# GATv2 layers on one core: table preparation and first projection as one stage, pair by pair

## The chip, the cores and the metric

The kernel runs on one core of a Trainium2 chip. The metric is the device time of one execution in microseconds (us). The profile is of one execution and divides its span by engine: PE (TensorE), DVE (VectorE), ACT (ScalarE), POOL (GpSimd) and SP (SyncE, which here only issues DMAs).

## The reference

12,500 nodes with 128 features and 200,000 edges, sorted by destination. Two layers of graph attention (four heads of 32), each followed by a feed-forward network and a normalisation; a last normalisation over the input plus the result.

```python
def gatv2(x, src, dst, wl, bl, wr, br, att, bias):
    xl = (x @ wl + bl).reshape(N, H, C)
    xr = (x @ wr + br).reshape(N, H, C)
    e = jax.nn.leaky_relu(xl[src] + xr[dst], NEG_SLOPE)
    alpha = jnp.einsum('ehc,hc->eh', e, att)
    amax = jax.ops.segment_max(alpha, dst, num_segments=N)
    ex = jnp.exp(alpha - amax[dst])
    denom = jax.ops.segment_sum(ex, dst, num_segments=N)
    a = ex / (denom[dst] + 1e-16)
    out = jax.ops.segment_sum(xl[src] * a[:, :, None], dst, num_segments=N)
    return out.reshape(N, H * C) + bias

h = gatv2(x, src, dst, ...)
h = layer_norm(h + ffn(h, ...), ...)
h = gatv2(h, src, dst, ...)
h = layer_norm(h + ffn(h, ...), ...)
return _layernorm(x + h)
```

## The kernel before, in words

The nodes are padded to 98 tiles of 128 rows, the edges to 1,563 chunks of 128. The kernel runs six stages one after another, with a barrier between two: `prepare`, `project_input`, `edges` (layer 1), `dense`, `edges` (layer 2), `dense`. In each stage every engine has its own program, written out by hand, and semaphores order them; nothing is planned by a compiler.

`prepare` (L134) makes the tables that both edge stages read. An edge stage goes through 1,664 steps; a step is one chunk of edges with one tile of destination nodes, so a chunk that crosses into a new tile is taken twice. Which chunk belongs to a step is a staircase: the number of chunks whose end step lies below the step (L232). DVE counts it for 128 steps at a time over all 1,563 chunks, 13 times. From it follow the tile of each step and the index with which POOL gathers the pairs of source and destination chunks (13 indirect DMAs, L202). The tile numbers are turned by PE, written to memory, read back by all partitions, and become the row offsets (L242 to L249). When the gathers are in, DVE makes node numbers (L257) and flags (L261 to L265) out of them, and PE and DVE in turn transpose the 13 blocks of sources (L282, L271).

`project_input` (L302) computes xl and xr of the first layer. It takes the 98 tiles in 14 batches of seven. SP loads the transposed input of a batch, PE multiplies each tile with the 256 columns of both weights into four PSUM banks (two tiles to a bank), DVE adds the bias out of PSUM into SBUF (L374, which frees the bank), POOL stores the xl half to `xl_table` (L337), and the xr half is split into three bf16 parts whose sum is the fp32 value: ACT makes the high part (L403), DVE the rest (L381), ACT the middle part (L405), DVE the low part (L388). All of this is on 7 x 128 = 896 columns. The loop holds two batches, so each engine goes round it seven times.

`edges` (L408) gathers the xl rows of each step's edges with one indirect DMA on POOL (L522), 16 steps to a group and 104 groups, three groups ahead; PE, ACT and DVE compute scores, maxima and sums behind it.

Of the kernel before, what the change touches and what calls it, by code (L numbers as in the profile page):

```python
# [17 lines left out]
F32 = mybir.dt.float32  # L18
# [54 lines left out]
def build(nc, a, out):  # L73
    top = ExitStack()
    with top:
# [31 lines left out]
        prepare(nc, a, m, flag_rows, node_rows, tile_of_step, tile_offsets)  # L107
        project_input(nc, a, m, xl_table)
# [25 lines left out]
def prepare(nc, a, m, flag_rows, node_rows, tile_of_step, tile_offsets):  # L134

    ctx = ExitStack()
    with ctx:
        def sem(name):
            return ctx.enter_context(nc.semaphore("p_" + name))

        area = Area(m["work"])
        last_dst = area.take(CHUNKS, I32)
        end_tile = area.take(CHUNKS, I32)
        chunk_no = area.take(CHUNKS, I32)
        end_step = area.take(CHUNKS)
        chunk_f = area.take(CHUNKS)
        before = area.take(CHUNKS)
# [8 lines left out]
        prep2 = area.at  # L156

        area2 = Area(m["work"])
        area2.at = prep2
        tiles_b = area.take(STEPS)  # L160
        trow = area.take(2 * (STEPS + 1), I32)
        pair_i = m["sums"][:, 0:2 * STEPS].bitcast(I32)
        pair_w = pair_i.rearrange("p (k w e) -> p k w e", k=SB, w=2)
        src_f = m["sums"][:, 2 * STEPS:3 * STEPS]
        dst_f = m["sums"][:, 3 * STEPS:4 * STEPS]
        nodes = m["sums"][:, 4 * STEPS:5 * STEPS].bitcast(BF16)[:, 0:STEPS]
        flags = m["sums"][:, 5 * STEPS:6 * STEPS + STEPS].bitcast(BF16)[:, 0:2 * STEPS]
        ps = [ctx.enter_context(nc.psum_tensor(f"p_ps{i}", [P, 512], F32)) for i in range(2)]

        loaded, iotas, stair = sem("loaded"), sem("iotas"), sem("stair")  # L170
        ident0, gathered, tiles_out, tiles_in = sem("ident0"), sem("gathered"), sem("tiles_out"), sem("tiles_in")
        turned, moved, rows_out, flags_out, v = sem("turned"), sem("moved"), sem("rows_out"), sem("flags_out"), sem("v")
        tables, tT, tC = sem("tables"), sem("tT"), sem("tC")
        block = ctx.enter_context(nc.Block())

        @block.sync
        def _(sp):
            sp.dma_start(last_dst, a["last_dst"].partition_broadcast(P)).then_inc(loaded, 16)
            sp.wait_ge(tC, 1)
            sp.dma_start(tile_of_step, tcol[0:SB, :]).then_inc(tiles_out, 16)  # L180
            sp.wait_ge(tiles_out, 16)
            sp.dma_start(tiles_b, tile_of_step.rearrange("k p -> (k p)").partition_broadcast(P)).then_inc(tiles_in, 16)
            sp.wait_ge(rows_out, 1)
            sp.dma_start(tile_offsets.rearrange("a b -> (a b)").partition_broadcast(1), trow[0:1, :]).then_inc(flags_out, 16)
            sp.wait_ge(tables, 1)
            sp.dma_start(flag_rows.rearrange("(k p) f -> p k f", p=P),
                         flags.rearrange("p (k f) -> p k f", k=SB)).then_inc(flags_out, 16)
            sp.dma_start(node_rows.rearrange("(k p) e -> p k e", p=P),
                         nodes.rearrange("p (k e) -> p k e", k=SB)).then_inc(flags_out, 16)
            sp.wait_ge(flags_out, 48)  # L190

        @block.gpsimd
        def _(pool):
            nc.gpsimd.iota(chunk_no, pattern=[[1, CHUNKS]], base=0, channel_multiplier=0).then_inc(iotas, 1)
            nc.gpsimd.iota(step_i, pattern=[[P, SB]], base=0, channel_multiplier=1).then_inc(iotas, 1)
# [9 lines left out]
            pool.wait_ge(gathered, 16 * SB)  # L205

        @block.vector
        def _(dve):
            n = [0]

# [1009 lines left out]
```

## Time and profile before

| What | us |
|---|---|
| Median of three runs | 5123.08 (5121.67 to 5127.96) |
| The profiled execution, its time | 5116.49 |
| Its span | 5114.8 |
| PE, PE weight load, DVE, ACT, POOL busy | 4082.9, 3245.2, 3282.4, 1720.0, 3476.2 |

How to read the rows: times are us from the start of the span unless marked ns. A row of the timeline has the start, the duration, the engine, the line, the operation, output and input by name, shapes and types, the number of instructions merged, and in brackets how long the engine stood idle before and who released it. A row of a group has the busy time in all and the mean of one in ns, then the idle time before them. A row of a stretch has its bounds, its length, the busy time of PE, PE weight load, DVE, ACT and POOL each with a count of instructions, the clock granted to PE as a share of 2.4 GHz, the share of the DMA engines and GB/s. SPq and the like are an engine's issue queue.

### The profile page before, as it was taken

Reading aid. Unit: us, or ns where it says so; the run is one execution under the profiler, and the core shown is the slowest. Engines: PE = TensorE matmul, PEld = TensorE weight load, DVE = VectorE, ACT = ScalarE, POOL = GpSimd, SP = SyncE. Lnnn points to the kernel's source line nnn. Section 1 sums busy time; section 2 is a strip of 40 time slices with the busy share of each in tenths; the row PEclk is TensorE's granted clock in tenths of the full one; section 3 lists DMA queues with packets and bytes.
Section 4 is the critical chain, followed back from the end, with each engine's and each line's share of the span. In section 5 each row is a group of like instructions: output and inputs, shape, how many; then the busy total and the mean of one; then the engine's idle time right before and its main releaser. Section 6 shows DMA issues by size and latency. Waiting matters only on the chain. (4 is left out here: it accounts for less than half of the span.)

```text
span 5114.8 us, 151061 instructions
## 1 busy us (share of the span) xinstructions
PE 4082.9 (80%) x46396; PEld 3245.2 (63%) x46396; DVE 3282.4 (64%) x10737; ACT 1720.0 (34%) x3302; POOL 3476.2 (68%) x3462
## 2 busy tenths in 40 slices
PE   3688888888888888887868888888888888888686
PEld 2566666666666666665656666666666666666565
DVE  6566666666666666665765666666666666666588
ACT  1333333333333333332323333333333333333243
POOL 1677777777777777772347777777777777777421
PEclk9789989899989999998988998999899999989899
DMA  3322222222222222220012222222222222222211
GB/s 104 102 80 78 83 79 79 79 82 79 79 79 79 83 79 80 78 74 20 18 42 75 83 80 79 80 79 83 79 79 80 79 83 79 80 80 79 61 44 50
DMA packets 218192, 382.13 MB, mean 75 GB/s; under 512 B 64798, under 2 KB 133803, under 8 KB 217963
## 3 DMA queue, kind: packets, MB, share of 16 engines
q0 software_dynamic: 108912, 226.44, 17.1%
q1 hardware_dynamic: 109052, 153.49, 9.0%
q14 instruction: 188, 1.54, 0.1%
q8 instruction: 40, 0.66, 0.1%
HBM read 359.12 MB, written 20.57 MB: 74 GB/s over the span
## 5 line engine op out<-in xcount | busy, mean ns | idle before, releaser
L522 POOL DMA_INDIRECT work<-xl_table,work x3328 | 3266.9, 982 | 1020.2 <-issue 1002.5
L556 PE MATMUL e_z<-ident,work 128*128 128x128 f32 x3328 | 1124.6, 338 | 455.7 <-issue 330.6
L558 PE MATMUL e_z<-work,xr 128*128 128x128 bf16 x9984 | 1393.3, 255 | 0.0
L789 DVE TENSOR_TENSOR sums<-sums,e_o 128x132 f32 x3328 | 962.8, 289 | 508.5 <-PE e_o L583 203.9
L583 PE MATMUL e_o<-work 128*128 128x132 f32 x6656 | 1077.7, 295 | 185.3 <-DVE sums L789 109.7
L558 PEld LDWEIGHTS e_z<-work,xr 128*128 x9984 | 1080.9, 116 | 174.1 <-issue 0.7
L583 PEld LDWEIGHTS e_o<-work 128*128 128x128 f32 x6656 | 845.1, 190 | 393.0 <-DVE sums L789 378.2
L658 ACT ACTIVATE work<-e_z 128x512 f32<-128x512 f32 x832 | 496.8, 597 | 1624.3 <-PE e_z L558 1447.1
L556 PEld LDWEIGHTS e_z<-ident,work 128*128 128x128 f32 x3328 | 561.6, 169 | 562.7 <-issue 483.6
L570 PE MATMUL e_scores<-work,att 128*32 128x128 f32 x13312 | 563.0, 289 | 0.1
L733 DVE TENSOR_REDUCE work<-e_small 128x80 f32<-128x240 f32 x208 | 84.8, 408 | 745.2 <-PE e_small L608 676.0
L781 DVE TENSOR_TENSOR work<-work 128x512 f32<-128x512 f32 x832 | 554.2, 686 | 0.0
L659 ACT ACTIVATE work<-e_z 128x512 f32<-128x512 f32 x832 | 492.5, 592 | 0.0
L650 ACT CAST work<-e_t 128x1024 f32<-128x1024 bf16 x416 | 421.1, 1012 | 30.5 <-PE e_t L542 13.4
L680 ACT COPY work<-e_scores 128x128 f32<-128x128 f32 x208 | 55.1, 265 | 1020.5 <-DVE work L806 1020.5
L570 PEld LDWEIGHTS e_scores<-work,att 128*32 128x32 f32 x13312 | 328.9, 113 | 65.5 <-issue 3.5
L542 PE MATMUL e_t<-ident,work 128*128 128x128 bf16 x3328 | 261.4, 222 | 0.0
L542 PEld LDWEIGHTS e_t<-ident,work 128*128 128x128 bf16 x3328 | 189.8, 99 | 86.2 <-issue 86.0
L1010 PE MATMUL d_y<-work 128*128 128x128 f32 x1568 | 206.6, 295 | 13.9 <-ACT work L1066 13.9
L1010 PEld LDWEIGHTS d_y<-work 128*128 128x128 f32 x1568 | 200.4, 210 | 25.9 <-ACT work L1066 16.6
L702 DVE TENSOR_SCALAR work<-work,node 128x1024 bf16<-128x1024 bf16 x416 | 206.2, 497 | 0.0
L1066 ACT ACTIVATE work<-d_u,work 128x512 f32<-128x512 f32 (+1 forms) x224 | 142.0, 634 | 139.6 <-PE d_u L1000 133.9
(122 smaller groups left out, 3510.8 us busy)
## 6 DMA issues: line engine op xcount, KB each, us to landing
work<-node_rows SPq DMA_DIRECT2D x208, 512.0 KB
work<-xl_table,work POOLq DMA_INDIRECT x3328
work<-flag_rows SPq DMA_DIRECT2D x832, 16.0 KB
work<-in_xT SPq DMA_DIRECT2D x14, 448.0 KB, 3.5
xl_table<-work POOLq DMA_DIRECT2D x14, 448.0 KB, 3.3
xl_table<-work SPq DMA_DIRECT2D x14, 448.0 KB, 3.0
work<-in_x SPq DMA_DIRECT2D x14, 448.0 KB, 4.1
out<-work SPq DMA_DIRECT2D x14, 448.0 KB, 3.0
```

The lines of the kernel that those rows point to most:

```text
L522: nc.gpsimd.indirect_dma_start(out=xg[b][:, s, 0:D], out_offset=None, in_=xl_table, in_offset=bass.IndirectOffsetOnAxis(ap=idx[b][:, s:s + ...
L542: i = nc.tensor.transpose(t_ps[:, k * P:(k + 1) * P], selT[b][:, half * (G // 2) + k, :], ident16[:, :])
L556: nc.tensor.matmul(zs, xg[b][:, s, 0:D], ident[:, :], is_transpose=True, start=True, stop=False)
L558: last_i = nc.tensor.matmul(zs, m["xr3"][:, bass.ds(tiles[s] + i * D, D)], selT[b][:, s, :], start=False, stop=(i == 2))
L570: i = nc.tensor.matmul(score_ps[32 * k:32 * (k + 1), 0:P], m["att"][:, ATT - Q * R - R * q:ATT - R * q], z[q % 2][part][:, k * P:(k + 1) * P],
L583: i = nc.tensor.matmul(o_ps[(b * (G // 2) + p) % 3][:, (s % 2) * W:(s % 2 + 1) * W], sel32[b][:, s, :], xg[b][:, s, :], start=True, stop=True)
L650: nc.scalar.copy(sel32[b][:, half * (G // 2):(half + 1) * (G // 2), :], t_ps[:, :].rearrange("p (s n) -> p s n", n=P)).then_inc(sel32_made, 1)
L658: nc.scalar.activation(z[q % 2][0], z_ps[q % 2][:, :], ACT.Copy, scale=SLOPE).then_inc(z_parted, 1)
L659: nc.scalar.activation(z[q % 2][1], z_ps[q % 2][:, :], ACT.Relu, scale=1.0 - SLOPE).then_inc(z_parted, 1)
L781: nc.vector.tensor_tensor(x4, x4, part[:, :, D:W].unsqueeze(3).to_broadcast([P, Q, H, C]), ALU.mult).then_inc(messages, 1)
L789: nc.vector.tensor_tensor(to, to, o_ps[(c * (G // 2) + s // 2) % 3][:, (s % 2) * W:(s % 2 + 1) * W], ALU.add).then_inc(folded, 1)
L1010: i = nc.tensor.matmul(y_ps[n][:, at], u[n][:, f, at], w2[:, f, :], start=(f == 0), stop=(f == FB - 1))
```

## The change

`prepare` and `project_input` become one stage, `begin`. The tiles are taken in 49 pairs, one PSUM bank to a pair and six banks in turn, in straight-line code without loops. PE puts the bias into the bank before the product: the bias is split into three bf16 rows on partitions 0, 32 and 64, and a matmul with ones adds them. ACT copies the xl half out of PSUM into one of six buffers and casts the xr half to the high part, DVE takes the rest straight out of PSUM (which frees the bank), and middle and low parts follow one and two pairs later. SP loads the input in seven pieces of 14 tiles and does all the stores, one for each pair. The work of the tables lies between the pairs at fixed places: the tile column at pair 4, the offsets at 14, the tables at 22, the sources from 31 to 43. A count of the staircase goes over the 256 chunks around the steps, with the number of chunks before them added. The memset of the offsets' row covers two columns instead of 3,330, two conversions of the end steps are gone, and the two conversions of the gathered pairs are one in place.

```diff
@@ build
-        prepare(nc, a, m, flag_rows, node_rows, tile_of_step, tile_offsets)
-        project_input(nc, a, m, xl_table)
+        begin(nc, a, m, xl_table, flag_rows, node_rows, tile_of_step, tile_offsets)
@@ begin (in place of prepare and project_input)
+        PAIRS = TILES // 2
+        LOAD = 7
+        BANKS = 6
+        STAGED = 6
+        RESTS = 4
+        WIDE = 2 * D
+        xT = [area.take(LOAD * 2 * P) for _ in range(3)]
+        staged = [area.take(WIDE) for _ in range(STAGED)]
+        rest = [area.take(WIDE) for _ in range(RESTS)]
...
+        TURN_TILES, TURN_SRC, CAST = 6, 30, 22
+        def bank(n, which):
+            return ps[n % BANKS][:, :].rearrange("p (t w d) -> p t w d", t=2, w=2)[:, :, which, :]
 
         @block.sync
+            def load(k):
+                wait(sp, made, (k - 2) * LOAD)
+                sp.dma_start(xT[k % 3], a["xT"][:, k * LOAD * 2 * P:(k + 1) * LOAD * 2 * P]).then_inc(x_in[k % 3], 16)
+            sp.dma_start(end_tile, a["last_dst"].partition_broadcast(P)).then_inc(last_in, 16)
...
+            load(0)
+            load(1)
...
+            for n in range(PAIRS):
+                if n == 4:
+                    sp.wait_ge(tile_kept, 1)
+                    sp.dma_start(tile_of_step, tcol[0:SB, :]).then_inc(tiles_out, 16)
+                    sp.wait_ge(tiles_out, 16)
+                    sp.dma_start(tiles_b, tile_of_step.rearrange("k p -> (k p)").partition_broadcast(P)
+                                 ).then_inc(tiles_in, 16)
+                if n == 16:
+                    sp.wait_ge(offsets_made, 1)
...
+                if n == 40:
+                    sp.wait_ge(tables, 1)
...
+                if n % LOAD == 0 and n // LOAD + 2 < PAIRS // LOAD:
+                    load(n // LOAD + 2)
+                sp.wait_ge(xl_kept, n + 1)
+                sp.dma_start(xl_table[n * 2 * P:(n + 1) * 2 * P, :].rearrange("(t p) d -> p t d", p=P),
+                             halves(staged[n % STAGED])).then_inc(stored[n % STAGED], 16)
 
         @block.tensor
+            for n in range(PAIRS):
+                k, j = n // LOAD, n % LOAD
+                if j == 0:
+                    pe.wait_ge(x_in[k % 3], 16 * (k // 3 + 1))
+                wait(pe, rest_made, n - BANKS + 1)
+                for t in range(2):
+                    at_ps = ps[n % BANKS][:, t * WIDE:(t + 1) * WIDE]
+                    nc.tensor.matmul(at_ps, ones, bias3, start=True, stop=False)
+                    i = nc.tensor.matmul(at_ps, xT[k % 3][:, (2 * j + t) * P:(2 * j + t + 1) * P], m["wproj"][:, :],
+                                         start=False, stop=True)
+                i.then_inc(made, 1)
+                if n == TURN_TILES:
+                    pe.wait_ge(stair, 1)
+                    nc.tensor.transpose(turn_ps[0][0:SB, 0:P], tile_of, m["ident"][:, :]).then_inc(tile_turned, 1)
+                if n == TURN_SRC:
+                    pe.wait_ge(cast, 1)
+                    pe.wait_ge(tile_kept, 1)
+                if TURN_SRC <= n < TURN_SRC + SB:
+                    s = n - TURN_SRC
+                    wait(pe, src_kept, s - 1)
+                    nc.tensor.transpose(turn_ps[s % 2][:, 0:P], pair_w[:, s, 0, :], m["ident"][:, :]).then_inc(turned, 1)
 
         @block.scalar
+            def part_mid(n):
+                act.wait_ge(rest_made, n + 1)
+                nc.scalar.copy(x3[:, 2 * n:2 * n + 2, 1, :], halves(rest[n % RESTS])).then_inc(mid, 1)
+            for n in range(PAIRS):
+                act.wait_ge(made, n + 1)
+                wait(act, stored[n % STAGED], 16 * (n // STAGED))
+                nc.scalar.copy(halves(staged[n % STAGED]), bank(n, 0)).then_inc(xl_kept, 1)
+                nc.scalar.copy(x3[:, 2 * n:2 * n + 2, 0, :], bank(n, 1)).then_inc(hi, 1)
+                if n:
+                    part_mid(n - 1)
 
         @block.vector
+            def part_rest(n):
+                dve.wait_ge(hi, n + 1)
+                wait(dve, low, n - RESTS + 1)
+                nc.vector.tensor_tensor(halves(rest[n % RESTS]), bank(n, 1), x3[:, 2 * n:2 * n + 2, 0, :],
+                                        ALU.subtract).then_inc(rest_made, 1)
+            def part_low(n):
+                dve.wait_ge(mid, n + 1)
+                nc.vector.tensor_tensor(x3[:, 2 * n:2 * n + 2, 2, :], halves(rest[n % RESTS]),
+                                        x3[:, 2 * n:2 * n + 2, 1, :], ALU.subtract).then_inc(low, 1)
...
+            link(nc.vector.tensor_copy(bias_part[0], bias))
+            link(nc.vector.tensor_tensor(bias_rest, bias, bias_part[0], ALU.subtract))
+            link(nc.vector.tensor_copy(bias_part[1], bias_rest))
+            link(nc.vector.tensor_tensor(bias_part[2], bias_rest, bias_part[1], ALU.subtract))
+            for i in range(2):
+                link(nc.vector.tensor_copy(bias3[32 * i:32 * i + 1, :], bias_part[i][32 * i:32 * i + 1, :]))
+            nc.vector.tensor_copy(bias3[64:65, :], bias_part[2][64:65, :]).then_inc(bias_made, 1)
 
             for k in range(SB):
-                link(nc.vector.tensor_scalar(before, end_step, step_no[:, k:k + 1], None, ALU.is_lt, ALU.add,
-                                             accum_out=chunk_of[:, k:k + 1]))
+                lo, up = max(0, (k - 1) * P), min(CHUNKS, (k + 1) * P)
+                link(nc.vector.tensor_scalar(below[:, 0:up - lo], end_step[:, lo:up], step_no[:, k:k + 1], float(lo),
+                                             ALU.is_lt, ALU.add, accum_out=chunk_of[:, k:k + 1]))
...
+            for n in range(PAIRS):
+                part_rest(n)
+                if n >= 2:
+                    part_low(n - 2)
+                if n == TURN_TILES - 2:
+                    keep_tiles()
+                if n == 14:
+                    make_offsets()
+                if n == CAST:
+                    make_tables()
+                if TURN_SRC + 1 <= n < TURN_SRC + 1 + SB:
+                    keep_src(n - TURN_SRC - 1)
```

## Rows read from the trace of the kernel before

**Rows 1.** The page, its first line

```profile
span 5114.8 us, 151061 instructions
```

**Rows 2.** Busy time by stretch: the two stages that are merged

```profile
0.00:73.00 73.00, 4.95 (x14) 2.39 (x14) 52.39 (x81) 0.00 (x0) 16.76 (x21) 1.00 0.20 64
73.00:158.00 85.00, 53.62 (x196) 42.69 (x196) 59.41 (x84) 35.24 (x35) 13.22 (x15) 0.89 0.46 154
```

**Rows 3.** Groups of POOL's instructions, 160 to 2400 and 2660 to 4800 us

```profile
L522 POOL DMA_INDIRECT work<-xl_table,work x1664 | 1629.8, 979 | 511.9 <-issue 502.3 <-ACT work L644 5.1 <-PE e_o L583 4.6
...
L522 POOL DMA_INDIRECT work<-xl_table,work x1655 | 1628.4, 984 | 505.5 <-issue 497.4 <-PE e_o L583 6.7 <-ACT work L644 1.4
```

**Rows 4.** Timeline: a gather of the preparation, the projection's end, the first edge gather

```profile
42.46 2.20 POOL L202 DMA_INDIRECT sums<-in_pair_chunks,work  x1 [0.30 <-issue]
...
156.93 1.09 DVE L388 TENSOR_TENSOR xr<-work,xr 128x896 bf16<-128x896 f32 x1 [1.09 <-ACT xr L405]
...
160.19 1.03 POOL L522 DMA_INDIRECT work<-xl_table,work  x1 [5.10 <-ACT work L644]
```

**Rows 5.** Timeline of DVE in the preparation, and four bias adds of the projection

```profile
4.30 0.97 DVE L225 CAST work<-work 128x1563 f32<-128x1563 int32 x1
...
7.33 1.79 DVE L229 TENSOR_TENSOR work<-work 128x1563 f32<-128x1563 f32 x1
...
34.26 0.18 DVE L237 CAST work<-work 128x13 int32<-128x13 f32 x1
...
90.36 2.21 DVE L374 TENSOR_TENSOR work<-i_ps,bproj 128x512 f32<-128x512 f32 x4
```

**Rows 6.** Groups of instructions by line and shape

```profile
L232 DVE TENSOR_SCALAR_CACHE_REDUCE work<-work 128x1563 f32<-128x1563 f32 x13 | 23.9, 1841 | 0.5
...
L374 DVE TENSOR_TENSOR work<-i_ps,bproj 128x256 f32<-128x256 f32 x14 | 5.8, 415 | 0.0
...
L680 ACT COPY work<-e_scores 128x128 f32<-128x128 f32 x208 | 55.1, 265 | 1020.5 <-DVE work L806 1020.5
...
L405 ACT CAST xr<-work 128x896 f32 x14 | 13.1, 938 | 19.0 <-DVE work L381 19.0
...
L353 PE MATMUL i_ps<-wproj,work 128*128 128x256 f32 x196 | 53.6, 438 | 23.8 <-DVE work L374 15.1 <-DMA work<-in_xT 8.7
...
L271 DVE CAST srcs<-p_ps 128x128 int16<-128x128 f32 x13 | 3.3, 292 | 2.8 <-PE p_ps L282 2.8
```

**Rows 7.** Timeline of ACT: two instructions back to back

```profile
175.69 0.60 ACT L658 ACTIVATE work<-e_z 128x512 f32<-128x512 f32 x1 [16.15 <-PE e_z L558]
176.18 0.59 ACT L659 ACTIVATE work<-e_z 128x512 f32<-128x512 f32 x1
```

**Rows 8.** Timeline of PE in the projection: four matmuls in a row

```profile
85.53 1.03 PE L353 MATMUL i_ps<-wproj,work 128*128 128x256 f32 x4
```

**Rows 9.** Busy time by stretch: offsets, tables, four microseconds of the projection

```profile
41.85:50.33 8.48, 0.00 (x0) 0.00 (x0) 7.59 (x6) 0.00 (x0) 6.96 (x6) 1.00 0.28 88
54.75:66.34 11.59, 0.00 (x0) 0.00 (x0) 10.76 (x21) 0.00 (x0) 0.00 (x0) 1.00 0.00 0
...
102.00:106.00 4.00, 4.00 (x13) 3.21 (x12) 3.77 (x6) 1.86 (x2) 0.93 (x1) 0.57 0.36 143
```

**Rows 10.** Timeline of the preparation: SP, DVE and PE

```profile
35.30 0.39 SPq L180 DMA_DIRECT2D tile_of_step<-work  x1
...
36.65 0.35 SPq L182 DMA_DIRECT2D work<-tile_of_step  x1
...
45.21 2.83 DVE L247 MEMSET work<- 1x3330 int32 x1 [0.75 <-DVE resets L245]
...
54.75 1.89 DVE L253 CAST sums<-sums 128x1664 f32<-128x1664 int32 x1 [4.41 <-DMA sums<-in_pair_chunks,work]
...
67.38 0.69 PE L282 MATMUL p_ps<-ident,sums 128*128 128x128 f32 x2 [0.17 <-DVE srcs L271]
```

**Rows 11.** DMA issues, 0 to 160 us: count, KB each, median us to landing

```profile
work<-in_xT SPq DMA_DIRECT2D x14, 448.0 KB, 3.5
xl_table<-work POOLq DMA_DIRECT2D x14, 448.0 KB, 3.3
work<-tile_of_step SPq DMA_DIRECT2D x1, 832.0 KB, 5.1
```

More of the change, by code:

```diff
@@ L167, in prepare @@
[L167 to L173, printed above, removed]
@@ L174, in prepare, with spare @@
-        block = ctx.enter_context(nc.Block())
+        ones = area.take(P, BF16)
+        bias_part = [area.take(WIDE, BF16) for _ in range(3)]
+        bias_rest = area.take(WIDE)
+        bias3 = area.take(WIDE, BF16)
+        at = [0]
+        def spare(columns, dt=F32):
+            v = m["sums"][:, at[0]:at[0] + columns]
+            at[0] += columns
+            return v if dt == F32 else v.bitcast(dt)
+        pair_i = spare(2 * STEPS, I32)
+        pair_f = m["sums"][:, 0:2 * STEPS]
+        pair_w = pair_f.rearrange("p (k w e) -> p k w e", k=SB, w=2)
@@ new lines, in begin @@
+        stair, tile_turned, tile_kept = sem("stair"), sem("tile_turned"), sem("tile_kept")
+        tiles_out, tiles_in, gathered = sem("tiles_out"), sem("tiles_in"), sem("gathered")
+        offsets_made, tables, tables_out, cast = sem("offsets_made"), sem("tables"), sem("tables_out"), sem("cast")
+        turned, src_kept, v = sem("turned"), sem("src_kept"), sem("v")
+        bias_made, made, xl_kept, hi, rest_made, mid, low = (
+            sem(s) for s in ("bias_made", "made", "xl_kept", "hi", "rest_made", "mid", "low"))
@@ L192, in _ @@
+            for b in range(STAGED):
+                sp.wait_ge(stored[b], 16 * len(range(b, PAIRS, STAGED)))
+            sp.wait_ge(att_in, 16 * H)
+            sp.wait_ge(tables_out, 48)
         @block.gpsimd
@@ L263, in _ @@
-            link(nc.vector.memset(f4[:, :, 0, 0:1], 1.0))
-            link(nc.vector.memset(f4[:, :, 1, P - 1:P], 1.0))
-            nc.vector.tensor_scalar(f4[:, :, 0, :], f4[:, :, 0, :], RESET, None, ALU.mult).then_inc(tables, 1)
-            nc.vector.tensor_copy(src_f[:, 0:1], src_f[:, 0:1]).then_inc(turned, 1)
-            for k in range(SB):
-                dve.wait_ge(moved, k + 1)
-                c = slice(k * P, (k + 1) * P)
-                nc.vector.tensor_copy(m["srcs"][:, c], ps[k % 2][:, 0:P]).then_inc(turned, 1)
@@ L273, in _ @@
[L273 to L282 removed]
+            dve.wait_ge(ident0, 2)
@@ L285, in load_projection, with load_att @@
+            part_low(PAIRS - 2)
+            part_low(PAIRS - 1)
+def load_att(sp, a, m, layer, sem):
+    for h in range(H):
+        sp.dma_start(m["att"][h * C:(h + 1) * C, ATT - Q * R + h:ATT - Q * R + h + 1],
+                     a[f"c{layer}_att"][h * C:(h + 1) * C, :]).then_inc(sem, 16)
 def load_projection(sp, a, m, layer, sem):
```

254 lines of the change are left out of this document (83 added, 171 removed).

## The prediction

> **What bounds the kernel now.** I read the page first: the span is 5114.8 us [rows 1]; the profiled execution took 5116.5 us, 6.6 below the median of 5123.1. Then the busy time by stage: the two stages that the change merges fill 0 to 158 us, table preparation 73 us and first projection 85 us. In the first DVE is busy 52 of 73 us and TensorE 5; in the second no engine is above 59 of 85 [rows 2]. Everything behind, some 4,957 us, keeps its code. Its larger part, the two edge stages, goes at the pace of POOL's gathers: 1,664 in a layer, 1,630 us busy plus 512 us of nearly pure issue, 1.287 us each [rows 3]. So what is saved ahead of the first gather moves the end one for one. It stands at 160.19 us, 2.2 behind the end of the projection's last subtraction [rows 4]; I look only for the moment at which the merged stage ends, 158.0 now.
>
> Preparation is a chain on DVE. The sum of tile and chunk numbers is made at 7.33, then 13 counts over 1,563 columns take 1.84 each and a little between them, and the index is ready at 34.44 [rows 5, 6]. The projection is a chain too: DVE adds bias out of PSUM, ACT and DVE take turns on 896 columns, and PE can't go on before DVE is back: 14 batches, some 5 us each.
>
> **Start of the merged stage.** Two conversions of 0.97 us fall away (the row at 4.30 is one) [rows 5]; but the last destinations are known to be there only at 5.3, so I put the end steps at 8.0, not at 7.2. New in front of the counts are seven bias instructions of 256 or fewer columns. The 256-column add takes 0.415 [rows 6]: 2.9 if all cost that, 1.5 if half; two are such adds, I take 2.6: PE may start at 10.6. A count shrinks by 1,307 columns at 1.09 ns (1.84 at 1,563 against 0.415 at 256), to about 0.48, with 0.04 behind it; two are shorter still: 6.5 for 13. Four small instructions as before, 0.8: the index stands at 18.0 in place of 34.4, **16 us** sooner. Five small initialisations moved behind it are 1.0. DVE takes the first pair at **19.0**. POOL's 13 gathers start 16 us earlier and end near 38, hidden until DVE's pair 22.
>
> **Pace of a pair.** ACT has three instructions on 256 columns. From 0.265 for 128 columns and 0.59 for 512, a PSUM read of 256 is 0.37; from 0.938 for 896 an SBUF one is 0.40 [rows 6, 7]. Back to back they overlap by 0.1: the one of 0.60 is followed after 0.49 [rows 7]. With all overlaps 0.85 a pair, with each lost to a wait 1.15; I take **0.90**. DVE: two of 0.415, each less 0.08 of overlap (four adds, three of 0.68 and one of 0.415, take 2.21 together) [rows 5], 0.67. PE: an fp32 product is recorded as two matmuls (196 for 98 tiles) [rows 6], at 2.4 GHz 0.22 apart (four in 1.03, the last with its drain) [rows 8], so 0.87 a pair; two bf16 bias matmuls lie between nothing and 0.43 together, I take half: **1.1** at 2.4 GHz, 2.2 at 1.2 GHz. PE is thus slower than ACT, but has a start: from 10.6 to 19 it fills its six banks, even if it starts at the low level. ACT has 29 pairs to go to pair 31 at its own pace, fed from the banks and from what PE makes while DVE does tables: 19.5 + 26.1 = 45.6.
>
> **What DVE's other work adds.** DVE is one pair behind ACT; while DVE does tables ACT gets 1.2 us further and stops, and PE stops once six banks are full.
> - Offsets, at pair 14: 8.48 us before, less a memset of 2.83 over 3,330 columns that shrinks to two [rows 9, 10]: 5.7, less 1.2: **4.5**.
> - Tables, at pair 22: 11.59 before, with two strided conversions of 1.89 that become one contiguous one over 3,328 columns [rows 9, 10]. At the rate of the contiguous 0.97 [rows 5] it is 2.0, at the strided one 3.7. I take the first, the nearer pattern: 9.9, less 1.2: **8.7**.
> - The tile column's copy at pair 4 waits for nothing: PE's pair 6 needs only DVE's first rest.
> - Turning the sources, pairs 31 to 43: PE's transpose behind pair n waits for the copy in DVE's iteration n-1, and PE's pair n+1 is queued behind that transpose. So PE's lead is gone. Loop: hand-over 0.17 [rows 10], transpose 0.07, pair 1.1 with 0.16 of drain, ACT's two 0.64, DVE's two 0.67, its copy 0.29 [rows 6], hand-overs 0.2: 3.3 us for two iterations, 1.65 each at 2.4 GHz, 2.2 at 1.2. The granted clock of the projection was 0.89 in the mean and 0.57 in the stretch where PE had just paused [rows 2, 9]; I take 1.8, for 12 pairs **21.6**. Then five pairs at PE's 1.1, **5.5**.
>
> **What SP's queue adds.** Its 49 stores, five loads of 917 KB and the table transfers stand in one queue; at 0.4 an issue that is 20 us of 70. At pair 4 SP waits until the tile write is back (1.35 before, from 35.30 to 36.65), and then loads 832 KB, landed in 5.1 [rows 10, 11]. The stores of pairs 4 and 5 are behind that, and ACT needs pair 4's buffer for pair 10, near 27; it is free between 27 and 30. 0 to 3 us, I take **1.5**. Later loads hold a store up 2 to 3 us, less than the 5.4 that six buffers last. Before, stores went over POOL's queue, loads over SP's, and each landed in 3.3 to 3.5 us [rows 11]. The Trainium skill (DMA: Bandwidth & Descriptors, "Queues, rings and completion order") says that a DMA engine alternates between queue rows but takes each ring in order. By that the upper end would come, and the sum be 1.5 longer; no row of this trace shows a small store behind a large load.
>
> Sum: 45.6 + 4.5 + 8.7 + 21.6 + 5.5 + 1.5 = 87.4 for ACT's last pair. Its store needs 0.4 to issue and some 2.3 to land (448 KB needed 3.3); DVE's tail is shorter. End **90**, in place of 158: **68 us** less, 5048.5 against the profiled execution, 5123.1 - 68 = **5055** as a median. ACT's seven table loads of the old loop become one, under DVE's counts.
>
> **Rivals.**
> - *TensorE low throughout.* 49 pairs at 2.2 from 10.6 are 118, all of DVE's tables beneath them, end near 121: **5086**. For: 0.57 in the row [rows 9]. Against: the new stage gives PE more to do per microsecond, and only the table holes (8 us without a matmul at most) are longer than before. The Trainium skill (TensorE: Matmul & The Clock Gate, "A second HAM failure mode: psum-queue depth-cycling") warns that going round PSUM banks with short idle times makes the clock swing between its levels; swinging is what this trace has, being always low is not. Chance 0.06.
> - *Hand-overs set the pace everywhere*, as in the turning stretch: 1.6 for all pairs to 31, 0.7 above my pace, times 29, 20 us more: **5075**. For: a pair passes PE, ACT, DVE, ACT, DVE. Against: six banks and four rests lie between. 0.13.
> - *Fewer stalls*: pace 0.85, turning at 1.5, no store stall: 1.5 + 3.6 + 1.5 less, and 1.5 where tables run beside ACT: **5047**. 0.10.
> - *Slower: the edge stages lose the gather pace.* A gather of the preparation took 2.20 us, not about 1, while DVE had its long two-input instruction beside it [rows 4]. If the new timing lets DVE strike one more gather in 40 for 1.2 us, 3,328 gathers lose 100 us: **5155**. From one in 58 on, 0.021 us each, the gain is gone. Against: both layers go at 1.287 and 1.289 [rows 3], though they start at different moments. 0.02.
> - *Merged but one behind the other* (a wait whose order I misread keeps pairs until the tables are done): only the counts' 16, the memset's 2.8 and the old table loads' 9 are won, **5095**. 0.03.
>
> **How the numbers follow.** The main case has 0.63. Its bounds: ACT's pace -1.5 to +7, conversion +1.7, turning -2 to +5, store 1.5 either way, loads ahead of later stores +3, PE's bias matmuls -1 to +3, the start 1, the median 3 either way; not all at once, so 5044 to 5068 is its own range. With the hand-over rival and a part of the low clock the range is **5042 to 5084**. A measurement tells about 0.2%, 10 us, from no change. Faster by more 0.96, within it 0.01, slower by more 0.03 (the gather rival, and what I do not see).
>
> **What the profile after should show.** First gather of the edge stage near 92 us; index at 18; counts of about 0.48; ACT's starts 0.9 apart per pair up to pair 31 but for holes of 4.5 and 8.7; then pairs at 1.8; gathers at 1.287. It is wrong if pairs take over 1.3 outside the turning stretch, if ACT stands over 5 us for a store, or if a layer's length changes by more than 10 us.

## The result, and the profile after

The changed kernel takes **5049.02 us** (median of four runs, 5046.05 to 5050.82); the kernel before, with one run more than above, 5124.72 (5121.67 to 5127.96). The ratio is **0.9852**, 95% interval 0.9835 to 0.9869: 1.5% faster. The forecast was 5055 in a range of 5042 to 5084.

The page of the changed kernel, its first line and the busy times:

```profile
span 5047.7 us, 151093 instructions
PE 4091.3 (81%) x46494; PEld 3245.9 (64%) x46494; DVE 3245.9 (64%) x10756; ACT 1732.3 (34%) x3415; POOL 3456.2 (68%) x3448
```

The span is 67.1 us shorter [rows 1]. Busy time says little of that: DVE lost 36.5 us, PE gained 8.4. The timeline of POOL at the first gather, and of DVE at the start and the end of the merged stage, says where it went:

```profile
17.82 0.17 DVE L382 CAST work<-work 128x13 int32<-128x13 f32 x1
18.86 0.76 DVE L316 TENSOR_TENSOR work<-b_ps,xr 128x256 f32<-128x256 f32 x2
...
67.65 0.42 DVE L316 TENSOR_TENSOR work<-b_ps,xr 128x256 f32<-128x256 f32 x1
...
91.94 0.42 DVE L316 TENSOR_TENSOR work<-b_ps,xr 128x256 f32<-128x256 f32 x1 [0.33 <-ACT xr L298]
92.28 1.08 DVE L321 TENSOR_TENSOR xr<-work,xr 128x256 bf16<-128x256 f32 x3
...
94.91 0.96 POOL L542 DMA_INDIRECT work<-xl_table,work  x1 [60.32 <-ACT work L664]
```

The stage ends at 93.36 and the first gather starts at 94.91, 65.3 us sooner than at 160.19 [rows 4]. POOL's groups of the two edge layers (93 to 2,350 us and 2,600 to 4,800 us), with idle time behind the bar, answer to [rows 3]:

```profile
L542 POOL DMA_INDIRECT work<-xl_table,work x1664 | 1637.4, 984 | 566.9 <-issue 502.3 <-ACT work L664 60.3 <-PE e_o L603 4.3
...
L542 POOL DMA_INDIRECT work<-xl_table,work x1664 | 1624.8, 976 | 508.0 <-issue 505.4 <-ACT work L664 1.4 <-PE e_o L603 1.2
```

The mean gather takes 984 and 976 ns where it took 979 and 984; the 60.3 behind ACT is the merged stage itself. Between these two executions layer 1 is 7.3 us longer (2143.9 against 2136.6 from its first gather to its last), and layer 2 is 12.6 us shorter. Layer 2 as a stretch, before and then after:

```profile
2667.93:4811.91 2143.98, 1759.19 (x21632) 1409.52 (x21633) 1344.11 (x4606) 737.08 (x1444) 1637.10 (x1664) 0.90 0.28 80
```

```profile
2610.71:4742.12 2131.41, 1753.85 (x21642) 1403.19 (x21643) 1353.09 (x4609) 738.29 (x1444) 1624.77 (x1664) 0.91 0.29 81
```

The last experiment below comes back to this. The groups of the merged stage (0 to 94 us), the costs of a pair among them:

```profile
L274 PE MATMUL b_ps<-wproj,work 128*128 128x256 f32 x196 | 61.7, 417 | 0.0
...
L292 ACT CAST xr<-work 128x256 bf16<-128x256 f32 x49 | 21.7, 442 | 16.2 <-DVE work L316 16.2
L316 DVE TENSOR_TENSOR work<-b_ps,xr 128x256 f32<-128x256 f32 x49 | 20.6, 422 | 20.9 <-ACT xr L298 18.9
...
L297 ACT COPY work<-b_ps 128x256 f32<-128x256 f32 x49 | 19.4, 397 | 30.1 <-PE b_ps L274 20.5 <-DMA xl_table<-work 8.8
...
L377 DVE TENSOR_SCALAR_CACHE_REDUCE work<-work 128x256 f32<-128x256 f32 x11 | 5.3, 480 | 0.4
```

L297 is ACT's copy of the xl half, the first instruction of a pair, and so the place where ACT waits for a bank and for its buffer. **8.8 us of it are waits for stores**, for which the forecast had 1.5. ACT's timeline has them one by one, with the two holes that DVE's tables make:

```profile
31.64 0.37 ACT L297 COPY work<-b_ps 128x256 f32<-128x256 f32 x1 [5.10 <-DMA xl_table<-work]
...
33.69 0.37 ACT L297 COPY work<-b_ps 128x256 f32<-128x256 f32 x1 [1.09 <-DMA xl_table<-work]
...
38.13 0.37 ACT L297 COPY work<-b_ps 128x256 f32<-128x256 f32 x1 [2.64 <-DMA xl_table<-work]
...
45.58 0.41 ACT L292 CAST xr<-work 128x256 bf16<-128x256 f32 x1 [4.24 <-DVE work L316]
...
61.55 0.41 ACT L292 CAST xr<-work 128x256 bf16<-128x256 f32 x1 [8.27 <-DVE work L316]
```

The first three are pairs 10, 11 and 13, which need the buffers of pairs 4, 5 and 7. SP's issues, and three of the stretches in question with the one behind them (columns as before; the last two are the DMA share and GB/s), show what stood around those stores:

```profile
25.08 0.35 SPq L223 DMA_DIRECT2D sums<-tile_of_step  x1
25.48 1.54 SPq L238 DMA_DIRECT2D xl_table<-work  x3
27.07 0.80 SPq L207 DMA_DIRECT2D work<-in_xT  x1
27.91 11.00 SPq L238 DMA_DIRECT2D xl_table<-work  x7
```

```profile
28.00:30.00 2.00, 2.00 (x13) 1.43 (x12) 0.00 (x0) 0.00 (x0) 1.39 (x3) 1.00 0.97 270
30.00:32.00 2.00, 1.17 (x7) 0.62 (x5) 0.00 (x0) 0.36 (x2) 1.70 (x2) 1.00 1.13 393
...
36.00:38.00 2.00, 1.20 (x7) 0.65 (x5) 0.00 (x0) 0.00 (x0) 0.00 (x0) 1.00 1.01 339
38.00:40.00 2.00, 0.70 (x5) 0.56 (x6) 1.09 (x3) 1.87 (x7) 0.00 (x0) 1.00 0.32 98
```

The store of pair 4 is issued right behind the 832 KB load of the tile numbers and lets ACT go 6.2 us later (25.48 to 31.64); that of pair 7 is issued right behind an 896 KB input load, and lets ACT go 10.2 later (27.91 to 38.13). From 26 to 38 us the 16 DMA engines are full (a share of 0.96 to 1.13). The DMA issues of the stage put the two beside the median of their kind (columns: count, KB each, median us from issue to landing):

```profile
work<-in_xT SPq DMA_DIRECT2D x7, 896.0 KB, 7.3
xl_table<-work SPq DMA_DIRECT2D x49, 128.0 KB, 2.2
```

### The profile page after: what moved, and what is told of

The parts are those of the page before. It is cut to its first block and busy times, and to the rows that moved or that the text cites. A ratio compares the mean times of both kernels' runs of the same rounds, so it can differ in the third digit from the quotient of the medians.

```text
span 5047.7 us, 151093 instructions
## 1 busy us (share of the span) xinstructions
PE 4091.3 (81%) x46494; PEld 3245.9 (64%) x46494; DVE 3245.9 (64%) x10756; ACT 1732.3 (34%) x3415; POOL 3456.2 (68%) x3448
## 5 line engine op out<-in xcount | busy, mean ns | idle before, releaser
L578 PEld LDWEIGHTS e_z<-work,xr 128*128 x9984 | 1069.4, 114 | 174.5 <-issue 0.7
```

The costliest lines, as they stand in the source:

```text
L578: last_i = nc.tensor.matmul(zs, m["xr3"][:, bass.ds(tiles[s] + i * D, D)], selT[b][:, s, :], start=False, stop=(i == 2))
```

## The experiments

Each changes the kernel after; each edit stands ahead of its numbers. The merged stage moves the end one for one, so I compare the start of the first gather (94.91 above), with the time beside it. Two questions were open: what makes the stores late (what is ahead of them in SP's one queue, or that all engines are full whatever the order), and whether the terms of the sum (counts, tables, turning, bias) have the sizes that the forecast gave them.

**The kernel after once more**, as the measure of the others.

> The changed kernel itself, beside the next ones on the same chip. First edge gather within 0.7 us of 94.91, ACT's waits for stores again 8 to 10 us (if they are set by where the loads and gathers lie, and not by chance), time 1.2 to 1.6% below the kernel before.

5051.48 us (5045.3 to 5055.6), ratio 0.9847 (0.9834 to 0.9861). First gather at 95.82, 0.9 later than in the first profile where I had expected 0.7 at most; store waits 5.32, 1.02 and 2.72: they belong to the kernel, not to one execution.

**Twelve buffers for the stores.**

```diff
-        STAGED = 6
+        STAGED = 12
```

> Twelve buffers for the xl halves in place of six. After the change ACT stands 8.8 us for stores between 26 and 39 us (3 waits, the longest 5.1), and the first edge gather is at 94.91 us. Theory A (each late store stands behind an 832 or 896 KB load in SP's own ring, for one landing): with twelve buffers ACT needs the store of pair 4 only for pair 16, some 5 us later plus the offsets' hole, so these waits fall under 2 us and the first gather comes at 86 to 88. Rival B (all sixteen DMA engines are full from 26 to 38 us, 340 to 420 GB/s, and stores can't keep up however many buffers there are): over 4 us of ACT's waits stay, first gather after 90. Rival C (TensorE, 1.09 us a pair, is what ACT would wait for instead): ACT's wait moves to PE, first gather after 91.

The group of ACT's copy:

```profile
L297 ACT COPY work<-b_ps 128x256 f32<-128x256 f32 x49 | 19.9, 405 | 21.1 <-PE b_ps L274 20.1
```

No wait for a store is left, and the first gather is at 86.10, 8.8 us sooner than 94.91: the whole of the waits, given back nowhere. The time of the one run is 5045.74. The stores themselves are not faster (4.8 us in the median to landing, where it was 2.2). This prices the stall; it doesn't say what makes the stores late.

**Big loads on ACT's queue**, the tile numbers and input loads 3 to 6.

```diff
@@ sync
-                    sp.wait_ge(tiles_out, 16)
-                    sp.dma_start(tiles_b, ...).then_inc(tiles_in, 16)
...
-                if n % LOAD == 0 and n // LOAD + 2 < PAIRS // LOAD:
-                    load(n // LOAD + 2)
+                if n == 0:
+                    load(2)
@@ scalar, behind part_mid(n - 1)
+                if n == 6:
+                    act.wait_ge(tiles_out, 16)
+                    act.dma_start(tiles_b, ...).then_inc(tiles_in, 16)
+                if n % LOAD == 0 and n and n // LOAD + 2 < PAIRS // LOAD:
+                    k = n // LOAD + 2
+                    act.wait_ge(made, (k - 2) * LOAD)
+                    act.dma_start(xT[k % 3], ...).then_inc(x_in[k % 3], 16)
```

> The 832 KB load of the tile numbers and the input loads from the fourth on are issued from ACT's queue; the stores stay on SP's, six buffers as before. Theory A (ring order in SP's queue makes the stores late): ACT's waits for stores fall from 8.8 to under 2 us though the same bytes move, less some 2 us that ACT spends on five issues; first gather at 87 to 90 in place of 94.91. Rival B (the DMA engines are full, whatever the queue): waits for stores stay at 5 us or more, first gather at 94 or later.

The two waits of ACT for a DMA:

```profile
25.86 0.37 ACT L294 COPY work<-b_ps 128x256 f32<-128x256 f32 x1 [1.66 <-DMA tile_of_step<-work]
...
36.64 0.37 ACT L294 COPY work<-b_ps 128x256 f32<-128x256 f32 x1 [5.58 <-DMA xl_table<-work]
```

First gather at 94.33, 5051.22 us: nothing won. The waits for stores 4 and 5 are gone, but these stores were issued at 23.6 and 24.1, ahead of the load of the tile numbers (25.4) and no longer behind it, so they say little about the queue. Store 7 does: it was issued at 26.25, right after load 3 as before, but with nothing large in its own queue. The view of that one store, from issue to landing, in the kernel after and then here:

```profile
DMA to landing us min/median/max: 10.1/10.1/10.1
```

```profile
DMA to landing us min/median/max: 10.3/10.3/10.3
```

It is as late as before, and ACT, which comes to it sooner, stands 5.58 us for it in place of 2.64. So this store is late without a load ahead of it in its queue. The Trainium skill (DMA: Bandwidth & Descriptors, "Queues, rings and completion order") has the engine alternate between queue rows but take each ring in order. The early stores don't test that here, since they left before the load; store 7 shows that a row of its own didn't free a store while the engines were full.

**Input loads six pairs later.**

```diff
-                if n % LOAD == 0 and n // LOAD + 2 < PAIRS // LOAD:
+                if n == 0:
+                    load(2)
+                if n > LOAD and n % LOAD == 6 and n // LOAD + 2 < PAIRS // LOAD:
                     load(n // LOAD + 2)
```

> The input loads from the fourth on are issued six pairs later (load 3 behind the store of pair 12, not of pair 6); six buffers, all on SP's queue as in the changed kernel. Moving loads and tile numbers to ACT's queue had left 7.3 us of ACT's waits, so the order in one ring is not the cause, the full DMA engines are. Theory B (the sum of bytes in the stretch sets it): 917 KB less at some 380 GB/s are 2.4 us less, waits of 5.5 to 7 in place of 8.8, first gather 2 to 3 us earlier. Rival A (each wait belongs to one load right ahead of the store): the third wait (2.6 us, the first store behind load 3) goes and the first of 5.1, behind the tile numbers, stays to 0.3 us.

First gather at 92.50 (5051.09 us). Of the three waits 5.54 and 0.81 stay (the two behind the tile numbers' load) and store 7's is gone with load 3: 6.4 in place of 8.8. That fits order and full engines alike.

**POOL's 13 gathers behind the first 15 pairs.**

```diff
             pool.wait_ge(stair, 1)
+            pool.wait_ge(xl_kept, 15)
```

> POOL's 13 gathers wait until ACT has kept 15 pairs, so that their 1.7 MB are out of the stretch in which stores are late; nothing else is moved. Theory B (full engines): about 1 MB less among the tile numbers, load 3 and the stores, ACT's waits for stores fall by 2.5 us or more, to 6 or less. If the gathers' many short packets take more than their share of bytes, to under 3. Rival A (the big load ahead of the store alone): the waits stay at 8 to 9. The gathers land later than pair 22 needs them (16.4 us from about 31), so DVE waits for them by some 5 us and the first gather says little; the waits for stores decide.

ACT's waits for stores:

```profile
30.25 0.37 ACT L298 COPY work<-b_ps 128x256 f32<-128x256 f32 x1 [3.53 <-DMA xl_table<-work]
...
32.62 0.37 ACT L298 COPY work<-b_ps 128x256 f32<-128x256 f32 x1 [0.57 <-DMA xl_table<-work]
...
35.00 0.37 ACT L298 COPY work<-b_ps 128x256 f32<-128x256 f32 x1 [1.43 <-DMA xl_table<-work]
```

The gathers stand in POOL's queue, never ahead of a store in SP's, and yet all three waits shrink without them, 5.5 in place of 8.8. The load of the tile numbers lands in 5.3 us in place of 5.7, store 7 in 7.9 in place of 10.1. So 3.3 us of the stall come from the gathers' traffic on the shared engines. (The first gather comes later, at 102.40: DVE's tables now wait 10.38 us for the late gathers. This run is read for the store waits alone.)

**PE's transposes of the sources three pairs later**, DVE's copies where they were.

```diff
-        TURN_TILES, TURN_SRC, CAST = 6, 30, 22
+        TURN_TILES, TURN_SRC, CAST, LEAD = 6, 30, 22, 3
@@ tensor
-                if TURN_SRC <= n < TURN_SRC + SB:
-                    s = n - TURN_SRC
+                if TURN_SRC + LEAD <= n < TURN_SRC + LEAD + SB:
+                    s = n - TURN_SRC - LEAD
```

> PE's 13 transposes of the sources stand three pairs later in its program; DVE's copies where they were. So PE no longer waits for DVE's copy of the iteration before. Theory A (the order in PE's queue takes away its lead and makes a loop of two iterations): the 12 intervals of DVE in the turning stretch fall from 1.57 to PE's own 1.2 (1.09 and a transpose), first gather 4 to 5 us earlier, near 90.4. Rival B (the hand-overs PE, ACT, DVE set the pace there in any case): 1.5 or more, first gather within 1 us of 94.91.

DVE's iterations in the turning stretch:

```profile
69.84 0.41 DVE L316 TENSOR_TENSOR work<-b_ps,xr 128x256 f32<-128x256 f32 x1
...
71.04 0.41 DVE L316 TENSOR_TENSOR work<-b_ps,xr 128x256 f32<-128x256 f32 x1
```

1.20 apart, where they were 1.95 and 1.2 in turn. First gather at 90.90 (5051.22 us), 4.0 us sooner. The lost lead is real: in the kernel after, PE's next pairs are queued behind a transpose that waits for DVE's copy. The time of this one run doesn't show the 4 us, which is less than its runs differ by; the experiment that adds it to the buffers, further below, does.

**The count over all 1,563 chunks.**

```diff
-        below = area.take(2 * P)
+        below = area.take(CHUNKS)
-                lo, up = max(0, (k - 1) * P), min(CHUNKS, (k + 1) * P)
+                lo, up = 0, CHUNKS
```

> The counts go over all 1,563 chunks again, everything else as after the change. Theory A (no pair passes before DVE has finished the counts, so they are wholly on the path): 13 counts of 1.88 in place of 0.52, index at 35.6 in place of 18.0, first gather 17 to 18 us later, near 112.5, time near 5067. Rival B (PE's six banks and ACT's work ahead hide a part): under 12 us later. Rival C (the later start takes the stores out of the full DMA stretch, since gathers and loads lie otherwise): 17.6 less up to 8.8.

The group of the counts:

```profile
L377 DVE TENSOR_SCALAR_CACHE_REDUCE work<-work 128x1563 f32<-128x1563 f32 x13 | 23.9, 1841 | 0.5
```

First gather at 114.15, 19.2 us later, of which 18.1 are the index (36.13 against 18.00). 5068.79 us (5065.45 to 5074.51), ratio 0.9876 (0.986 to 0.9893). The short count makes 19.2 of the 65.3 us by which the first gather came forward, over a quarter. The store waits stay at 8.8, 18 us later with the rest: they go with what the stretch holds, whenever it comes. (Of the 1.1 us above the index's 18.1, which I had not expected, 0.7 are in the tables' hole, 8.98.)

**No bias matmuls.** This kernel leaves the bias out, so its xl and xr are not those of the reference.

```diff
-                    nc.tensor.matmul(at_ps, ones, bias3, start=True, stop=False)
                     i = nc.tensor.matmul(at_ps, xT[...], m["wproj"][:, :],
-                                         start=False, stop=True)
+                                         start=True, stop=True)
```

> PE's bias matmuls are left out, so xl and xr of layer 1 lack their bias; DVE's preparation of the bias stays. A pair costs PE 0.87 in place of 1.09 us. Theory A (PE matters only in the turning stretch and for the last five pairs): 0.11 less for each of 12 intervals and 0.2 for each of the five, first gather 2 to 3 us earlier than 94.91. Rival B (PE is hidden everywhere): under 0.7 us. Rival C (PE sets the pace of the whole stage): 8 us or more.

First gather at 91.27 (5040.31 us, one run), 3.6 us sooner, more than the 2 to 3 I expected. Iterations of the turning stretch are 1.46, the last pairs 0.86 apart, so without them ACT's pace sets the last five and not PE's. Of the 3.6 us, 1.3 are in the turning stretch and 1.1 in the last five pairs; 1.7 come from shorter waits for stores (7.1 us), and the tables' hole is 0.8 longer. In the kernel after, each bias matmul takes 0.11 us (16.77 to 16.88), 0.22 a pair, which is the middle value of the forecast.

**Tables first, then the pairs** (DVE's and PE's table work ahead of pair 0, SP's loads and waits moved to match).

```diff
@@ vector
+            keep_tiles()
+            make_offsets()
+            make_tables()
+            for k in range(SB):
+                keep_src(k)
             for n in range(PAIRS):
...
-                if n == TURN_TILES - 2:
-                    keep_tiles()
-                if n == 14:
-                    make_offsets()
-                if n == CAST:
-                    make_tables()
-                if TURN_SRC + 1 <= n < TURN_SRC + 1 + SB:
-                    keep_src(n - TURN_SRC - 1)
```

> The same stage with the tables wholly ahead of the pairs: tile column, offsets, tables and sources first, then 49 pairs with nothing between. Theory A (what the merging hides is the wait for the gathers and DVE's tables behind PE's matmuls): gathers in at 38, tables to 47.6, sources to 53.2, then 49 pairs at PE's 1.09 and a slow start, 56 us, and a tail of 3: first gather near 112.5, 17.6 us later than 94.91; no wait for stores above 1 us, since tile load and gathers are over. Rival B (DVE's tables stood on the path in the merged stage just as well, so that merging hid little): within 6 us of 94.91. Rival C (pairs go at ACT's 0.85): first gather near 101.

DVE's timeline, where the tables wait for the gathers and where the pairs begin:

```profile
38.39 1.89 DVE L341 CAST sums<-sums 128x3328 f32<-128x3328 int32 x1 [6.96 <-DMA sums<-in_pair_chunks,work]
...
55.94 0.42 DVE L316 TENSOR_TENSOR work<-b_ps,xr 128x256 f32<-128x256 f32 x1 [2.52 <-ACT xr L298]
```

First gather at 111.81, 16.9 us later; 5071.18 us (5067.11 to 5072.45), ratio 0.9882 (0.9867 to 0.9897). Laying the tables between the pairs is worth those 17 us, net of the stores: ACT waits 1.5 us for them here, not 8.8. The other 48 are there with the stages one behind the other: they come from the start and from the loop of pairs, 49 at PE's 1.09 and so 53 us, where the old projection took 85 [rows 2].

**Twelve buffers and the later transposes together.**

```diff
-        STAGED = 6
+        STAGED = 12
...
-        TURN_TILES, TURN_SRC, CAST = 6, 30, 22
+        TURN_TILES, TURN_SRC, CAST, LEAD = 6, 30, 22, 3
```

> Twelve buffers and the transposes three pairs later, together. Alone they brought the first gather from 94.91 to 86.10 and 90.90. Theory A (two separate holes, and TensorE's 49 pairs of 1.09 with their slow start, about 70 us, not yet the bound): they add up, first gather at 81.5 to 83, time 12 to 13 us below the changed kernel. Rival B (TensorE becomes the bound once both are gone, as its lead is used up): first gather at 84 to 86, and ACT's waits name PE in the stretch before pair 30.

First gather at 82.31: 12.6 us sooner, against 8.8 + 4.0 = 12.8 for the two alone. 5039.24 us (5037.56 to 5043.57), ratio 0.9824 (0.9811 to 0.9838).

**In addition, offsets and tables cut into pieces**, one or two instructions after each pair in place of blocks of 4.8 and 9.6 us.

```diff
@@ vector
-                if n == 14:
-                    make_offsets()
-                if n == CAST:
-                    make_tables()
+                if 14 <= n < 18:
+                    make_offsets(n - 14)
+                if CAST <= n < CAST + 18:
+                    make_tables(n - CAST)
```

> Twelve buffers and the later transposes as before, and DVE's offsets and tables cut into pieces, one or two instructions behind each pair from 14 to 17 and 22 to 39, in place of blocks of 4.8 and 9.6 us. With both edits the first gather was at 82.31, and ACT still stood 17.8 us for DVE's rests. Theory A (what is left above TensorE's own time is these two holes, in which its six banks run full): PE comes to its bound, 10.7 us of start, three slow pairs and 46 at 1.09 with 13 transposes, 68.5, and a tail of 4 to 6: first gather at 73 to 76, time 7 to 9 us below the two edits. Rival B (DVE's sum of 19 + 49 x 0.67 + 14.4 + 2.7 us, 69, with its waits becomes the bound): 77 to 80. Rival C (the pieces of 1.9 us still stop ACT each time): above 80.

POOL's first gather, and what PE still waits for in the stage:

```profile
75.47 0.95 POOL L555 DMA_INDIRECT work<-xl_table,work  x1 [39.96 <-ACT work L677]
```

```profile
L273 PE MATMUL b_ps<-work 128*128 128x256 bf16 x98 | 27.1, 277 | 13.2 <-DVE work L386 10.7 <-DMA work<-in_xT 1.9 <-DVE work L316 0.6
```

**5030.44 us** (5027.21 to 5032.97), ratio 0.9808 (0.9795 to 0.9821), 19 us below the changed kernel and the best of all. Behind its start at 10.7 PE stands for 2.5 us here and 0.7 at the transposes, 3.2 in all. 10.7 + 49 x 1.09 + 3.2 is 67.3 of the 71.5 us at which DVE takes the last pair; 13 transposes of 0.11 and a start at half pace (see the last section) are most of the rest. So PE is now what bounds the stage; the holes came from the length of DVE's blocks, not from the work in them. Store waits of 0.31 and 1.19 are back, probably because ACT no longer stops so long for DVE.

**The kernel before once more.** The medians lie 10 us further apart than the first gathers do; where do these 10 us come from?

> The kernel before, profiled again. The first gather moved by 65.3 us (160.19 to 94.91), but medians lie 76 to 80 us apart; less its first gather, every form of the new kernel leaves 4955 to 4959 us by its median, the kernel before 4963 to 4969, while its one profiled execution (5116.5, the lowest of all its runs) left 4954.6. Theory A (what stands behind the first gather is some 10 us shorter in the new kernel, in most executions): this profile has its first gather at 160.2 within 0.5 and 4962 us or more behind it, with the excess in the edge stages' gathers (mean over 982 ns, or a longer wait for PE). Rival B (chance of the chips and few runs): 4953 to 4959 behind the first gather, and the median of these five within 5 us of 5120.

Its group of all gathers, and then the same group of the kernel after:

```profile
L522 POOL DMA_INDIRECT work<-xl_table,work x3328 | 3277.8, 985 | 1020.0 <-issue 1006.2 <-PE e_o L583 7.3 <-ACT work L644 6.4
```

```profile
L542 POOL DMA_INDIRECT work<-xl_table,work x3328 | 3262.1, 980 | 1074.9 <-issue 1007.7 <-ACT work L664 61.7 <-PE e_o L603 5.5
```

Median 5127.98 (5124.46 to 5131.83), ratio 1.0 (0.9991 to 1.0009). Its profiled execution (5128.64) has a span of 5126.9, and its first gather at 160.59, so 4966.3 us lie behind it. In the profiled execution of before it was 5114.8 - 160.19 = 4954.6, in that of after 4952.8. The 11.7 us between the two executions of one kernel are in the gathers: 3277.8 against 3266.9 us busy, 10.9. Its layer 1 took 2143.9 us, as in the kernel after, and its layer 2 2147.4.

By the medians less the first gather, the sets of runs of the new kernel and of its variants that ran more than once left 4954 to 4959 us, those of the kernel before 4965 to 4971. The profiles have it in layer 2: 2144.0 and 2147.4 us in the two of the kernel before, 2130 to 2136 in ten of the twelve new ones, 2137.8 and 2142.1 in the two others (late gathers, late loads). Layer 1 has no such gap: 2136.6 and 2143.9 before, 2136.6 to 2148.7 since.

## Why the prediction was right, and where it was not

**What moves the end: right, with a second term that I didn't see.** First gathers differ by 65.3 us, the medians by 75.7. The forecast took everything behind the first gather as unchanged, and carried over to the new kernel the 6.6 us by which the median of the kernel before lay above its profiled execution. Neither holds. The short profiled execution had gathers of 982 ns, one near the median of its set 985, and the new kernel's profiles 979 to 982; so some 10 us of the ratio come out of the gathers' own durations, nearly all in layer 2. Why they are shorter there, with the same code, was not tried and stays open. My own sign of being wrong, a layer whose length changes by more than 10 us, was met by layer 2 (-12.6).

**Start: right.** Index at 18.00 (18.0), DVE's first pair at 18.86 (19.0), counts of 0.48, PE from 10.71 (10.6). The wide count moved the index back by 18.1 us, 1.7 more than the gain of the whole stretch (34.44 to 36.13), which the added bias work and the rest cost.

**Pace: right.** From DVE's pair 0 (18.86) to its pair 31 (67.65) are 48.79 us; less the three holes (8.8, 4.24, 8.27) 27.5 are left, 0.89 a pair against 0.90. Undisturbed pairs took 0.85, the forecast's lower bound, and small waits the rest.

**Holes: right.** 4.24 (4.5) and 8.27 (8.7). The cast of 3,328 columns took 1.89, the value taken (2.0) and not the other end (3.7).

**Turning: right in mechanism, too long.** From pair 31 to pair 43 (86.50) are 18.9 us, 1.57 each, against 21.6. I had raised 1.65, the loop at 2.4 GHz, to 1.8 for a low clock; PE kept the high level there (granted clock 1.00 from 64.5 to 93 us), the matmuls of a pair at 2 x 0.54. So 2.7 too much. Moving the transposes proved the loop.

**Last five: right,** 86.50 to 91.94, 5.44 (5.5), at PE's 1.09; taking the bias matmuls away showed that it is PE's.

**Stores: the step that failed.** "0 to 3 us, I take 1.5": 8.8. Stores 4 and 5 cost 6.2 of it. I had ACT need the first buffer near 27 and get it between 27 and 30; it needed it at 26.5 and got it at 31.6. The 5.1 us of the 832 KB load [rows 11] were nearly right, 5.7, but the tile write came back later (2.1 us in place of 1.35), so the load began only at 25.1, and the store landed behind it: the upper end, and more. Store 7 cost the other 2.6. I had let later loads hold a store up for 2 to 3 us; load 3 landed in 10.3 and the store beside it in 10.1, more than the 5.4 that six buffers last. What I left out is the sum of the traffic: the tile numbers, load 3, 13 gathers and the stores all fall between 18 and 38 us. I had moved the gathers 16 us forward and called them hidden until DVE needs them; hidden from DVE they were, but not from the stores: 3.3 us of the stall. Store 7 is as late with no load ahead of it in its queue; for stores 4 and 5, how much is order and how much is sharing is open, since in the run that took the load out of their queue they also left before it. My second sign of being wrong, ACT over 5 us at one store, was met too (5.10).

The sum had ACT's last pair at 87.4; DVE took it from ACT at 91.94: stores +7.3, turning -2.7, and the rest cancels. The tail from there to the first gather took 3.0 us, 1.6 less than my store and hand-over, and so the gather came 2.9 after the 92 forecast. So part of the closeness is luck. The turning stretch and the tail, both taken too long, made up for 4.3 of the stores' 7.3 us, and layer 2's 10 us turned a start of the edges 2.9 us too late into a time 6 us below the forecast. The range held either way, but the median alone would have praised the wrong terms.

**Rivals.** PE low throughout: no, it left the low level at 16.2 us. It did go back twice, from 40.4 to 50.7 us (granted clock 0.51) after it had stood 1.6, 0.8 and 2.1 us between 31 and 39, and from 61.6 to 64.4 (0.53) after standing 4.6 us. The clock is thus a second price of stalls, but it cost next to nothing here: ACT had full banks, and waited 0.43 us for PE at 51.54, just ahead of the tables' hole. With twelve buffers PE came to the low level only at 52.4. Hand-overs everywhere: no, 0.85 outside the turning stretch. Fewer stalls (5047): nearest in time, but not what happened; one stall was larger, and the matched number is the gathers'. Slower gathers: no; layer 1's 984 ns are also what the kernel before showed in its second profile, and layer 2's 976 are faster. One behind the other: no; as a kernel of its own it costs 5071, not the 5095 given: its first gather came 48.4 us sooner than before, not 27.8, because the loop of pairs is itself shorter than the old projection by some 20 us more than the 9 that I counted.

## What to carry to other kernels

When stages are merged, add up the traffic of each stretch before calling a small DMA's latency that of its old row: a latency read from a row holds only for the traffic that stood beside it (a 448 KB load took 3.5 us in the old stage, one of 896 KB 10.3 in the full stretch), and the buffer behind a late store is what stalls (six more buffers gave back all 8.8 us). In an in-order engine put an instruction that waits for another engine a few places after the one that makes it ready, and cut long blocks of side work into pieces shorter than the lead of the buffers: these two took another 11 us. Compare phase lengths as well as medians, those of stages whose code did not change too, since terms of opposite sign can hide behind a good total.

## What the runs showed of the hardware that I had not expected

- PE's matmuls started at half pace although the clock column shows no low level there. PE's timeline of the kernel after, and the stretch that holds the first row's time:

```profile
11.73 0.42 PE L273 MATMUL b_ps<-work 128*128 128x256 bf16 x1
...
12.79 0.42 PE L273 MATMUL b_ps<-work 128*128 128x256 bf16 x1
...
16.77 0.27 PE L273 MATMUL b_ps<-work 128*128 128x256 bf16 x1
...
17.31 0.27 PE L273 MATMUL b_ps<-work 128*128 128x256 bf16 x1
```

```profile
10.70:16.20 5.50, 5.49 (x16) 3.63 (x17) 5.14 (x22) 1.29 (x4) 0.00 (x0) 1.00 0.67 261
```

  A tile takes 1.07 us up to 16.2 and 0.54 after, 1.2 and 2.4 GHz, with a granted clock of 1.00 in both. PE had done nothing before 10.71. In this start the distance between starts tells the level, and that column doesn't. Later it does: where tiles again take 1.07 us it says 0.51 and 0.53:

```profile
40.40:50.70 10.30, 7.37 (x22) 4.72 (x21) 9.69 (x21) 6.06 (x23) 0.00 (x0) 0.51 0.59 178
...
61.57:64.40 2.83, 2.83 (x9) 2.02 (x10) 2.62 (x8) 2.83 (x11) 0.00 (x0) 0.53 0.30 89
```

- ACT's recorded durations grow while it goes from one instruction to the next without a pause: the same cast (L292) is 0.41 at its first and 0.54 at 26.00, while one starts 0.26 to 0.31 after the other all along. Pace has to be read from starts:

```profile
19.32 0.41 ACT L292 CAST xr<-work 128x256 bf16<-128x256 f32 x1 [3.51 <-DVE work L316]
...
25.74 0.50 ACT L298 CAST xr<-b_ps 128x256 bf16<-128x256 f32 x1
26.00 0.54 ACT L292 CAST xr<-work 128x256 bf16<-128x256 f32 x1
```

- A 128 KB store landed in 2.2 us in the median of 49; stores 4 and 7, issued while the engines were full or just before, took 6.1 and 10.1, and store 7 took 10.3 in the run with no load ahead of it in its queue.
- The mean gather of one and the same kernel was 982 ns in one execution and 985 in another, which over 3,328 gathers is 10.9 us. And the mean of layer 2's 1,664 gathers moved from 984 and 986 ns to between 976 and 980 in eleven of twelve profiles (983 in the other), though only another stage was changed; why is open.
